# The router's threshold search of a two-layer transformer kernel: sixteen rounds of two bits for eleven of two and three, and the gates ten tiles earlier

## The chip, the cores and the metric

The kernel runs on all 8 cores of one Trainium2 chip. The metric is device microseconds (us) of the slowest core. Two cores share a batch: each gives 512 of its 1024 output tokens, both do the first layer for the whole batch, and every core does the first layer's attention for all four batches, since the router's threshold is taken over all tokens. The engines are TensorE (PE, with its weight loads as PEld), VectorE (DVE), ScalarE (ACT), GpSimd (POOL) and SyncE (SP).

## The reference

Two layers, each an attention block and a mixture of experts, each behind a layer norm with a scale and shift. What the change touches is the expert block of the first layer:

```python
logits = jnp.einsum('bld,ed->ble', x, gate_weight)
expert_k = B * L * CAPACITY
kth_val = jnp.sort(logits.reshape(-1))[expert_k - 1]
mask = (logits >= kth_val).astype(x.dtype)
gates = logits * mask
h = jax.nn.gelu(jnp.einsum('bld,ehd->bleh', x, w1) + b1, approximate=True)
y = jnp.einsum('bleh,edh->blde', h, w2) + b2.T[None, None]
out = jnp.einsum('blde,ble->bld', y, gates)
```

There are 4 x 1024 tokens, 8 experts and 32768 logits; kth_val is the logit of rank 3072. Each expert output y is multiplied by its token's gate, and the gate is zero where the logit is below kth_val.

## The kernel before

The first layer's attention fills most of the run. Then `layer_norm_router0` makes the normed tokens and all logits (on each core 128 partitions x 256 logits), and `experts` (layer 0) does the experts of the core's own 1024 tokens: 2 chunks of 512 tokens, 8 experts each, 4 tiles of 128 hidden rows per expert, so 64 tiles, t = 0 to 63. After it come the second layer's layer norm, attention and experts.

A tile's path. TensorE's `up` (three matmuls of 512 columns, L1526 to L1528) writes a PSUM bank of a ring of three; ScalarE applies the gelu (`active`, L1607) and takes the float16 high half (`hidden_high`, L1599); GpSimd subtracts to get the low half (`hidden_low`, L1621); TensorE's `down` (L1539, L1540, L1543) adds the tile into y. The order on TensorE is written out: `up` runs four tiles ahead, so tile t is the three matmuls of up(t + 4) and the three of down(t), and in the last four tiles only down is left. After every fourth tile VectorE evicts y (L1633).

The search. Every logit is a float whose bits, with the lower 31 flipped for negative numbers, order as an integer. The search fixes this integer (`key`) from its top bits down. A round of n bits tries 2^n - 1 values. Round k on VectorE:

- L1416 ORs the key with the round's trial bits, L1408 and L1409 turn the trials into floats (`flip`, `bound`); all three handle 3 or 7 integers a partition;
- L1420, once for each trial, compares the 256 logits of a partition with a bound and accumulates the count;
- an eviction of y, where one is due;
- then it waits for TensorE's `number` (L1568), a matmul with ones that sums the counts over the partitions, in TensorE's order right after tile t = 2 + 4k;
- L1430 counts the passed trials, L1431 turns that into an integer, L1432 shifts it and ORs it into the key.

Each of these waits for the one before it. The wait of TensorE at `number` is on the counts; behind it in the order stand all later tiles.

After the last round `gates0` makes the gates of the core's own tokens (L1440) and splits them into three bfloat16 parts (L1651 to L1654). TensorE turns them after tile 45 (L1573; `PARTS_AT`), VectorE copies them (L1658), and from tile 46 (`SPREAD_AT`) TensorE spreads one expert's gates per tile over the partitions (L1553), as far as that expert is finished. For each gate VectorE multiplies y (`weigh`, L1667) and adds it into the sum (L1682); a gate g waits for the weighing of gate g - 2. At the end of a chunk L1688 adds the sum to xT. When all engines are through, the next stage starts with L496.

Of the kernel before, what the change touches and what calls it, by code (L numbers as in the profile page):

```python
# [14 lines left out]
P = 128  # L15
# [43 lines left out]
I32 = mybir.dt.int32  # L59
ALU = mybir.AluOpType  # L60
# [28 lines left out]

ROUND_BITS = [2] + 10 * [3]
TRIALS = max(2 ** n - 1 for n in ROUND_BITS)
ROUND_SHIFT = [32 - sum(ROUND_BITS[:r + 1]) for r in range(len(ROUND_BITS))]


def trial_bits():


    bits = np.zeros((len(ROUND_BITS), TRIALS), np.int64)  # L100
    for r, n in enumerate(ROUND_BITS):
        for j in range(2 ** n - 1):
# [623 lines left out]

ROUND_FIRST, ROUND_GAP = 2, 8
GATES_AT = ((45, 46), (12, 14))  # L730


UNITS = [(0, 0), (0, 1), (1, 1), (4, 1), (2, 1), (1, 0),
# [645 lines left out]
def router_memory(nc, ctx, chip, layer, tiles):  # L1379


    def sb(what, shape, dt):
        return ctx.enter_context(nc.sbuf_tensor(f"router{layer}_{what}", shape, dt))

    def sem(what):
        return ctx.enter_context(nc.semaphore(f"router{layer}_{what}"))

    r = Router()
    r.gate, r.rest = (sb(w, [P, tiles, EXPERTS], F32) for w in ("gate", "rest"))
    r.parts = sb("parts", [P, tiles, 3, EXPERTS], BF16)  # L1390
    r.chain = sem("chain")
    if layer == 0:
        r.below = sb("below", [P, TRIALS, NTILE * EXPERTS], BF16)
        r.count, r.passed = sb("count", [P, TRIALS], F32), sb("passed", [P, TRIALS], F32)
        r.trial, r.flip, r.bound = (sb(w, [P, TRIALS], I32) for w in ("trial", "flip", "bound"))
        r.steps, r.digit, r.key = sb("steps", [P, 1], F32), sb("digit", [P, 1], I32), sb("key", [P, 1], I32)
        r.counted, r.summed = sem("counted"), sem("summed")
    else:
        r.shifted, r.one, r.first, r.second = (sb(w, [P, tiles, EXPERTS], F32) for w in ("shifted", "one", "first", "second"))
        r.stat = sb("stat", [P, tiles], F32)  # L1400
        r.ready, r.powers = sem("ready"), sem("powers")
    return r


def bound_of(nc, link, r, key, n):


    link(nc.vector.tensor_scalar(r.flip[:, 0:n], key, 31, 0x7FFFFFFF, ALU.arith_shift_right, ALU.bitwise_and))  # L1408
    link(nc.vector.scalar_tensor_tensor(r.bound[:, 0:n], r.flip[:, 0:n], -1, key, ALU.bitwise_xor, ALU.bitwise_xor))  # L1409


def count_round(nc, chip, link, r, k):


    n = 2 ** ROUND_BITS[k] - 1
    link(nc.vector.tensor_tensor(r.trial[:, 0:n], r.key[:].broadcast_to([P, n]), chip.trial_bits[:, k, 0:n], ALU.bitwise_or))  # L1416
    bound_of(nc, link, r, r.trial[:, 0:n], n)
    flat = chip.logits[:].rearrange("p t e -> p (t e)")
    for j in range(n):
        nc.vector.tensor_scalar(r.below[:, j, :], flat, r.bound[:, j:j + 1].bitcast(F32), 0.0, ALU.is_lt, ALU.add,  # L1420
                                accum_out=r.count[:, j:j + 1]).then_inc(r.counted, 1)


def close_round(nc, dve, link, r, k, number):


    n = 2 ** ROUND_BITS[k] - 1

# [6 lines left out]
def gates0(nc, chip, link, r, tiles):  # L1435


    bound_of(nc, link, r, r.key[:], 1)
    own = chip.logits[:, OWN * OWN_TILES:OWN * OWN_TILES + tiles, :]
    link(nc.vector.scalar_tensor_tensor(r.gate[:], own, r.bound[:, 0:1].bitcast(F32), own, ALU.is_ge, ALU.mult))  # L1440

# [36 lines left out]
def experts(nc, chip, layer, w_up, w_down, bias_name, shared, first_chunk, chunks):  # L1478
# [12 lines left out]
    ROUND_AT = {ROUND_FIRST + (ROUND_GAP * k) // 2: k for k in range(rounds)}  # L1491
    PARTS_AT, SPREAD_AT = GATES_AT[layer]
    with ExitStack() as ctx:  # L1493
# [14 lines left out]
        y = ctx.enter_context(nc.sbuf_tensor(f"y_sb{layer}", [P, len(UNITS_ALL), CHUNK], F32))  # L1508
        gates_b16 = ctx.enter_context(nc.sbuf_tensor(f"gates{layer}_b16", [3 * EXPERTS, tiles * P], BF16))
        r = router_memory(nc, ctx, chip, layer, tiles)  # L1510
        up_ready, active_ready, high_ready, low_ready = sem("up_ready"), sem("active_ready"), sem("high_ready"), sem("low_ready")
        down_done, y_taken = sem("down_done"), sem("y_taken")
# [111 lines left out]
        def _(dve):  # L1624
# [16 lines left out]
            if layer == 0:  # L1641
                link(nc.vector.memset(r.key[:], 0))
                for t, k in sorted(ROUND_AT.items()):
                    count_round(nc, chip, link, r, k)
                    evict_before(t)
                    close_round(nc, dve, link, r, k, number)
                gates0(nc, chip, link, r, tiles)
            else:
                gates1(nc, chip, dve, link, r, tiles)
# [598 lines left out]
```

## Time and profile before

| | us |
|---|---|
| median of 2 runs | 1337.45 (1337.43 to 1337.47) |
| profiled execution, its own time | 1336.45 |
| span of its slowest core (core 7) | 1334.7 |
| spans of the eight cores | 1329.3 to 1334.7 |
| TensorE busy | 1232.7 (92% of the span) |
| VectorE busy | 968.0 (73%) |
| GpSimd busy | 799.2 (60%) |
| ScalarE busy | 721.1 (54%) |
| first matmul of the layer 0 experts | 1003.3 |
| first `number` matmul of the search | 1010.45 |
| last instruction of the layer 0 experts ends | 1111.67 |

The experts of layer 0 take 108.4 us, 8% of the span. The profiled execution is 1.00 us under the median of the timed ones. The trace is of core 7, and every time in it counts from the span's start. Matmuls are pipelined: one of 512 columns is shown as 0.38 us long, but the next may start 0.22 us after it.

### The profile page before, as it was taken

To read this page: it belongs to the slowest core of one execution; us is meant where nothing else is said; L and a number is where in the kernel's file an instruction comes from. 1 tells how busy PE (TensorE), PEld (TensorE's weight loads), DVE (VectorE), ACT (ScalarE), POOL (GpSimd) and SP (SyncE) were. 2 spreads that over 40 slices of the span, in tenths; PEclk is the share of its full clock that TensorE was granted. 3 is DMA by queue.
4 is the path that set the end of the run, shared out by engine and by line. 5 is a ranking of instruction groups with operands and counts; after the bars stand their busy time and mean duration, and the time that the engine had idled before them with its cause. 6 is when DMAs were issued, how large, how long until landed. Compare 5 with 4: busy or idle time off the path is not lost. (4 is left out here: it accounts for less than half of the span.)

```text
span 1334.7 us, 25627 instructions; the slowest of 8 cores (1329.3 to 1334.7 us)
## 1 busy us (share of the span) xinstructions
PE 1232.7 (92%) x9837; PEld 527.8 (40%) x9837; DVE 968.0 (73%) x2264; ACT 721.1 (54%) x964; POOL 799.2 (60%) x577
## 2 busy tenths in 40 slices
PE   2499999999999999999999999999989998888897
PEld 2244444444444444444444444444454434111243
DVE  3857787777777677777778777778447987778245
ACT  2165555555655556555555545554427863267686
POOL 1455677665677665666655666556726861995066
PEclk9899999999999999999999999999989999579999
DMA  7000000000000000000000000000000001220000
GB/s 232 25 9 9 9 9 10 9 17 9 9 9 10 17 1 2 1 2 1 2 1 1 1 2 1 1 1 2 1 1 1 1 1 71 64 63 17 0 1 9
DMA packets 11373, 21.22 MB, mean 16 GB/s; under 512 B 1116, under 2 KB 5468, under 8 KB 10996
## 3 DMA queue, kind: packets, MB, share of 16 engines
q1 hardware_dynamic: 7092, 17.49, 4.1%
q10 hardware_dynamic: 4160, 2.10, 0.6%
q8 instruction: 79, 1.29, 0.4%
q14 instruction: 42, 0.34, 0.1%
HBM read 19.32 MB, written 0.26 MB: 15 GB/s over the span
## 5 line engine op out<-in xcount | busy, mean ns | idle before, releaser
L1237 POOL TENSOR_TENSOR total<-total,probs 128x1024 f32<-128x1024 f32 (+2 forms) x320 | 545.7, 1705 | 334.1 <-PE o L1003 314.3
L1116 ACT ACTIVATE probs<-pair_banks 128x1024 f32<-128x1024 f32 (+2 forms) x320 | 240.0, 768 | 300.9 <-PE pair_banks L993 161.5
L1287 DVE CUSTOM_DVE_ANT_0 masked<-pair_banks,consts_sb 128x384 bf16<-128x384 f32 (+3 forms) x512 | 222.7, 486 | 31.6 <-PE pair_banks L1032 28.1
L1003 PE MATMUL o<-probs,values 128*64 128x512 f32 (+3 forms) x1280 | 242.4, 482 | 0.4 <-ACT probs L1116 0.4
L1290 DVE TENSOR_REDUCE maxima<-pair_banks 128x2 f32<-128x1024 f32 x128 | 156.8, 1226 | 20.6 <-PE pair_banks L1032 14.2
L1621 POOL TENSOR_TENSOR hidden_low<-active,hidden_high 128x512 f16<-128x512 f32 x100 | 116.2, 1171 | 41.4 <-ACT hidden_high L1599 35.2
L1032 PE MATMUL pair_banks<-k_high,q_high 64*128 64x512 f16 (+3 forms) x768 | 128.2, 331 | 7.3 <-DVE maxima L1287 2.7
L977 PE MATMUL pair_banks<-q_high,k_high 64*128 64x512 f16 (+3 forms) x768 | 126.9, 327 | 4.0 <-ACT probs L1116 3.4
L981 PE MATMUL pair_banks<-q_low,k_high 64*128 64x512 f16 (+3 forms) x768 | 125.2, 323 | 0.0
L993 PE MATMUL pair_banks<-shift,shift_rows 64*128 64x512 f16 (+3 forms) x768 | 125.2, 323 | 0.0
L979 PE MATMUL pair_banks<-q_high,k_low 64*128 64x512 f16 (+3 forms) x768 | 125.2, 323 | 0.0
L1003 PEld LDWEIGHTS o<-probs,values 128*64 128x64 f32 x1280 | 69.6, 135 | 102.9 <-issue 100.9
L1362 DVE SCALAR_TENSOR_TENSOR xT<-pair_banks,mod,xT 128x1024 f32<-128x1024 f32 x32 | 41.1, 1284 | 84.2 <-PE pair_banks L1079 84.2
L2069 DVE TENSOR_REDUCE quad_maxima<-small 128x1 f32<-128x512 f32 x128 | 79.2, 682 | 20.3 <-PE small L1922 19.8
L1607 ACT ACTIVATE active<-hidden,cols 128x512 f32<-128x512 f32 x100 | 69.0, 692 | 28.6 <-PE hidden L1528 22.4
L1032 PEld LDWEIGHTS pair_banks<-k_high,q_high 64*128 64x128 f16 x768 | 37.1, 93 | 112.1 <-issue 43.2
L1116 ACT ACTIVATE total<-pair_banks 128x1024 f32<-128x1024 f32 x64 | 62.1, 1022 | 27.8 <-PE pair_banks L993 27.7
L977 PEld LDWEIGHTS pair_banks<-q_high,k_high 64*128 64x128 f16 x768 | 37.3, 94 | 99.2 <-DVEq L1279 32.6
L1275 DVE SCALAR_TENSOR_TENSOR q_low<-pair_banks,bqk,q_high 128x1024 f16<-128x1024 f32 x32 | 41.1, 1284 | 45.8 <-ACT q_high L1128 45.8
L2016 ACT ACTIVATE probs<-scores 128x1024 f32<-128x1024 f32 x64 | 61.5, 1023 | 14.7 <-PE scores L1942 13.6
L1079 PE MATMUL pair_banks<-normed,w_out 128*128 128x512 f32 x128 | 62.5, 611 | 3.7 <-ACT values L1148 2.6
L1311 DVE RECIPROCAL compact<-sums_turned 32x16 f32<-32x16 f32 x256 | 62.7, 245 | 4.1
(330 smaller groups left out, 2497.4 us busy)
## 6 DMA issues: line engine op xcount, KB each, us to landing
w_raw<-in_w SPq DMA_DIRECT2D x16, 256.0 KB, 2.7
mlp_raw<-in_up SPq DMA_DIRECT2D x9, 256.0 KB, 2.7
mlp_raw<-in_down SPq DMA_DIRECT2D x9, 256.0 KB, 2.7
xT<-in_xT SPq DMA_DIRECT2D x1, 2048.0 KB, 19.1
tokens<-in_L_attn_x ACTq DMA_DIRECT2D x3, 512.0 KB, 28.0
w_qkv_raw<-in_w_qkv SPq DMA_DIRECT2D x3, 512.0 KB, 14.6
rope_sb<-in_rope SPq DMA_DIRECT2D x1, 1536.0 KB, 7.9
wmod<-in_wmod SPq DMA_DIRECT2D x1, 768.0 KB, 10.1
```

Source lines behind the costliest of these rows:

```text
L977: pe.matmul(out[:, s, 0:n], k_high[par][rows, keys], q_high[par][rows, here], start=True, stop=False)
L979: pe.matmul(out[:, s, 0:n], k_low[par][rows, keys], q_high[par][rows, here], start=False, stop=False)
L981: pe.matmul(out[:, s, 0:n], k_high[par][rows, keys], q_low[par][rows, here], start=False, stop=False)
L993: pe.matmul(out[:, s, 0:n], chip.shift_rows[rows, :], shift[par][rows, here], start=False, stop=True).then_inc(score_ready, 1)
L1003: pe.matmul(o_psum[DH0 * s:DH0 * (s + 1), c, q0 - c * CHUNK:q0 - c * CHUNK + n], v[i % 2][:, j, s, :], probs_of(i, u)[:, s, :], start=(j = ...
L1032: first, ins = (pe.matmul(out[:, s, 0:n], q_high[par][rows, k * P:(k + 1) * P], k_high[par][rows, c * CHUNK:c * CHUNK + n], start=True, st ...
L1116: nc.scalar.activation(probs_of(i, u), src[:, :, 0:unit(u)[3]], ACT.Exp, scale=SCALE).then_inc(probs_ready, 1)
L1237: nc.gpsimd.tensor_tensor(acc, acc, probs_of(i, u), ALU.add).then_inc(added, 1)
L1287: nc.vector.tensor_tensor_reduce(masked[turn.bank][:, s, 0:n], src[:, s, 0:n], const(chip, "mask_strip")[:, CHUNK - n:], 1.0, LOWEST, ALU. ...
L1290: nc.vector.tensor_reduce(maxima[:, :, c, k:k + 1].rearrange("p s k -> p (s k)"), src[:], AX_X, ALU.max).then_inc(free, 1)
L1621: nc.gpsimd.tensor_tensor(low[t % RING][:], active[t % RING][:], high[t % RING][:], ALU.subtract).then_inc(low_ready, 1)
L2069: nc.vector.tensor_reduce(maxima[g % 2][:, j, k, c:c + 1], small[bank][:], AX_X, ALU.max).then_inc(small_free[bank], 1)
```

## The change

The search fixes two bits in each of 16 rounds, instead of two bits in the first and three in each of ten. A round comes after every second tile (t = 2, 4, ... 32) instead of every fourth (t = 2, 6, ... 42). The bounds of a round are made by one operation: `flip` depends only on the key's sign, so it is made once, after the first round, and then one tensor_scalar takes the trial bits, ORs the key and XORs the flip, both as scalars of the partition. The gates are turned after tile 35 and spread from tile 36 on.

```diff
-ROUND_BITS = [2] + 10 * [3]
+ROUND_BITS = 16 * [2]
...
-ROUND_FIRST, ROUND_GAP = 2, 8
-GATES_AT = ((45, 46), (12, 14))
+ROUND_FIRST, ROUND_GAP = 2, 4
+GATES_AT = ((35, 36), (12, 14))
...
-def bound_of(nc, link, r, key, n):
+def flip_of(nc, link, r, key, n):
     link(nc.vector.tensor_scalar(r.flip[:, 0:n], key, 31, 0x7FFFFFFF, ALU.arith_shift_right, ALU.bitwise_and))
-    link(nc.vector.scalar_tensor_tensor(r.bound[:, 0:n], r.flip[:, 0:n], -1, key, ALU.bitwise_xor, ALU.bitwise_xor))
+    link(nc.vector.tensor_scalar(r.flip[:, 0:n], r.flip[:, 0:n], -1, None, ALU.bitwise_xor))
...
     n = 2 ** ROUND_BITS[k] - 1
-    link(nc.vector.tensor_tensor(r.trial[:, 0:n], r.key[:].broadcast_to([P, n]), chip.trial_bits[:, k, 0:n], ALU.bitwise_or))
-    bound_of(nc, link, r, r.trial[:, 0:n], n)
+    if k == 0:
+        flip_of(nc, link, r, chip.trial_bits[:, 0, 0:n], n)
+        link(nc.vector.tensor_tensor(r.bound[:, 0:n], r.flip[:, 0:n], chip.trial_bits[:, 0, 0:n], ALU.bitwise_xor))
+    else:
+        if k == 1:
+            flip_of(nc, link, r, r.key[:], 1)
+        link(nc.vector.tensor_scalar(r.bound[:, 0:n], chip.trial_bits[:, k, 0:n], r.key[:, 0:1], r.flip[:, 0:1], ALU.bitwise_or, ALU.bitwise_xor))
...
-    bound_of(nc, link, r, r.key[:], 1)
+    link(nc.vector.tensor_scalar(r.bound[:, 0:1], r.key[:], r.flip[:, 0:1], None, ALU.bitwise_xor))
```

On VectorE one round stood like this before, from one `number` to the next (the x7 are the seven counts; a bound is made from key through trial and flip):

```order
L1430 TENSOR_SCALAR router_passed,router_steps<-number 128x7
L1431 CAST router_digit<-router_steps 128x1
L1432 SCALAR_TENSOR_TENSOR router_key<-router_digit,router_key 128x1
L1416 TENSOR_TENSOR router_trial<-router_key,trial_bits_sb 128x7
L1408 TENSOR_SCALAR router_flip<-router_trial 128x7
L1409 SCALAR_TENSOR_TENSOR router_bound<-router_flip,router_trial 128x7
L1420 TENSOR_SCALAR router_below,router_count<-logits,router_bound 128x256 x7
L1633 TENSOR_SCALAR y_sb<-y_0,cols 128x512
```

It now stands like this, for a round with an eviction (every second round has none; line numbers are the changed file's, five higher from here on):

```order
L1435 TENSOR_SCALAR router_passed,router_steps<-number 128x3
L1436 CAST router_digit<-router_steps 128x1
L1437 SCALAR_TENSOR_TENSOR router_key<-router_digit,router_key 128x1
L1422 TENSOR_SCALAR router_bound<-trial_bits_sb,router_key,router_flip 128x3
L1425 TENSOR_SCALAR router_below,router_count<-logits,router_bound 128x256 x3
L1638 TENSOR_SCALAR y_sb<-y_0,cols 128x512
```

Two operations left each round, four of seven counts left it, and there are five rounds more: 48 counts in all for 73.

On TensorE the end of the stage stood like this before, from tile 60 on (gate_0 and gate_1 are the two banks of the spread gates):

```order
L1553 MATMUL gate_1<-gates_b,gate_sel 128x512
L1539 MATMUL y_1<-hidden_high_0,w12T 128x512
L1540 MATMUL y_1<-hidden_high_0,w12T 128x512
L1543 MATMUL y_1<-hidden_low_0,w12T 128x512
L1553 MATMUL gate_0<-gates_b,gate_sel 128x512
L1539 MATMUL y_1<-hidden_high_1,w12T 128x512
```

And it stands like this now:

```order
L1548 MATMUL y_0<-hidden_low_3,w12T 128x512
L1544 MATMUL y_1<-hidden_high_0,w12T 128x512
L1545 MATMUL y_1<-hidden_high_0,w12T 128x512
L1548 MATMUL y_1<-hidden_low_0,w12T 128x512
L1558 MATMUL gate_0<-gates_b,gate_sel 128x512
L1544 MATMUL y_1<-hidden_high_1,w12T 128x512
```

The number of gate matmuls is the same, 16. Before, gates 0 to 13 followed tiles 46 to 59 one by one, with 14 after tile 60 and 15 after the last; now 0 to 10 follow tiles 36 to 46, and 11 to 14 stand after tiles 48, 52, 56 and 60, four tiles apart, with 15 again after the last.

## Rows read from the trace of the kernel before

**Rows 1.** Three stretches: length, each engine's busy us, granted clock, DMA.

```profile
1020.00:1026.00 6.00, 6.00 (x27) 2.71 (x26) 3.97 (x19) 4.57 (x8) 3.33 (x3) 0.86 0.00 1
1026.00:1069.50 43.50, 43.50 (x205) 19.48 (x203) 41.88 (x174) 37.67 (x64) 36.59 (x33) 1.00 0.00 1
1069.50:1082.00 12.50, 10.26 (x45) 4.13 (x45) 8.49 (x16) 6.71 (x12) 6.50 (x6) 0.86 0.00 1
```

**Rows 2.** Waits in the layer 0 experts: us in total, times, longest.

```profile
PEld number L1568 <- DVE router_below L1420: 6.5, 9, 2.9
```

**Rows 3.** Timeline, start and duration, from the first number to the second.

```profile
1006.42 11.38 POOL L1621 TENSOR_TENSOR hidden_low<-active,hidden_high 128x512 f16<-128x512 f32 x10 [5.36 <-ACT hidden_high L1599]
...
1010.45 0.28 PE L1568 MATMUL number<-router_count,ones 128*128 128x3 f32 x2
...
1010.77 0.16 DVE L1430 TENSOR_SCALAR_CACHE_REDUCE router_passed<-number 128x3 f32<-128x3 f32 x1 [5.44 <-PE number L1568]
...
1010.97 0.15 DVE L1431 CAST router_digit<-router_steps 128x1 int32<-128x1 f32 x1
...
1011.16 0.90 DVE L1432 SCALAR_TENSOR_TENSOR router_key<-router_digit,router_key 128x1 int32<-128x1 int32 x1
...
1013.22 1.08 DVE L1408 TENSOR_SCALAR router_flip<-router_trial 128x7 int32<-128x7 int32 x1
...
1018.38 0.60 PE L1568 MATMUL number<-router_count,ones 128*128 128x7 f32 x2 [2.45 <-DVE router_below L1420]
```

**Rows 4.** Timeline of the third round, after a number that came without a wait.

```profile
1025.40 0.28 PE L1568 MATMUL number<-router_count,ones 128*128 128x7 f32 x2
1025.54 0.38 PE L1526 MATMUL hidden<-h_high,w12T 128*128 128x512 f16 x1
...
1026.11 0.16 DVE L1432 SCALAR_TENSOR_TENSOR router_key<-router_digit,router_key 128x1 int32<-128x1 int32 x1
...
1026.31 1.15 DVE L1416 TENSOR_TENSOR router_trial<-router_key,trial_bits_sb 128x7 int32<-128x7 int32 x1
```

**Rows 5.** Timeline of a late round, from its number to the next.

```profile
1058.47 0.39 PE L1568 MATMUL number<-router_count,ones 128*128 128x7 f32 x2
...
1059.27 1.16 POOL L1621 TENSOR_TENSOR hidden_low<-active,hidden_high 128x512 f16<-128x512 f32 x1
...
1059.38 1.06 DVE L1432 SCALAR_TENSOR_TENSOR router_key<-router_digit,router_key 128x1 int32<-128x1 int32 x1
...
1060.89 5.04 POOL L1621 TENSOR_TENSOR hidden_low<-active,hidden_high 128x512 f16<-128x512 f32 x4 [0.46 <-ACT hidden_high L1599]
...
1063.09 0.47 DVE L1420 TENSOR_SCALAR_CACHE_REDUCE router_below<-logits,router_bound 128x256 bf16<-128x256 f32 x1
...
1063.49 0.47 DVE L1420 TENSOR_SCALAR_CACHE_REDUCE router_below<-logits,router_bound 128x256 bf16<-128x256 f32 x1
...
1063.89 0.75 DVE L1633 TENSOR_SCALAR y_sb<-y,cols 128x512 f32<-128x512 f32 x1
...
1064.03 0.39 PE L1568 MATMUL number<-router_count,ones 128*128 128x7 f32 x2
...
1069.53 0.39 PE L1568 MATMUL number<-router_count,ones 128*128 128x7 f32 x2
```

**Rows 6.** Timeline of TensorE at the turning of the gates.

```profile
1076.06 0.85 PE L1573 MATMUL gates_turned<-identb,router_parts 128*24 128x128 bf16 x8 [2.24 <-DVE router_parts L1654]
...
1079.52 0.46 PE L1553 MATMUL gate<-gates_b,gate_sel 24*128 24x512 bf16 x1
```

**Rows 7.** Timeline of the stage's end: last down, last eviction, last addition.

```profile
1105.49 0.39 PE L1543 MATMUL y<-hidden_low,w12T 128*128 128x512 f16 x1
...
1107.95 0.74 DVE L1633 TENSOR_SCALAR y_sb<-y,cols 128x512 f32<-128x512 f32 x1
...
1110.92 0.75 DVE L1688 SCALAR_TENSOR_TENSOR xT<-y_sb,mod,xT 128x512 f32<-128x512 f32 x1
```

**Rows 8.** Timeline of TensorE in the first layer's attention.

```profile
94.63 0.61 PE L1039 MATMUL pair_banks<-ident,minus_max 128*128 128x128 f16 x8 [0.77 <-DVE minus_max L1298]
95.07 0.38 PE L955 MATMUL pair_banks<-h_high,w_qkv 128*128 128x512 f16 x1
```

More of the change, by code:

```diff
@@ L1394, in router_memory @@
         r.count, r.passed = sb("count", [P, TRIALS], F32), sb("passed", [P, TRIALS], F32)
-        r.trial, r.flip, r.bound = (sb(w, [P, TRIALS], I32) for w in ("trial", "flip", "bound"))
+        r.flip, r.bound = (sb(w, [P, TRIALS], I32) for w in ("flip", "bound"))
         r.steps, r.digit, r.key = sb("steps", [P, 1], F32), sb("digit", [P, 1], I32), sb("key", [P, 1], I32)
```

## The prediction

> **What bounds the kernel now.** I read the page first: TensorE is busy 92% of the span, and the change lies in one stage of 108.4 us. So I read that stage alone: the table by stretches, then the waits, then the timeline from number to number. In the stretches [rows 1], TensorE has 43.5 of 43.5 us from 1026 to 1069.5, at full clock (1.00, the 2.4 GHz level), and VectorE 41.9. Both look full; who paces whom is told by the waits [rows 2]: the weights of `number` waited nine times for the last count. So the search sets the pace by a little, and the tiles stand behind it.
>
> How little: from 1025.40 to 1058.47 are six rounds of four tiles, 5.51 each [rows 4, 5]. Unwaited, `number` costs TensorE about 0.14 (it starts at 1025.40, the next matmul at 1025.54) [rows 4]. A matmul's step is 0.22 by the windows row (205 in 43.5 us, numbers included), so 1.29 a tile; four tiles and a number are about 5.3, and the rest, 0.2 a round, is waiting. TensorE loses far more in two places: 2.45 before the second number [rows 3] and 2.24 before the gates are turned [rows 6], both with a stretch of granted clock 0.86 behind them [rows 1], in which some matmuls ran at the lower level.
>
> What makes the small operations slow is GpSimd. In [rows 5] the key operation (L1432, one integer) runs 1.06 and ends at 1060.44; the GpSimd operation that was running when it started ends at 1060.43. At 1026.11 the same operation took 0.16, and the next one, started 0.20 later, took 1.15 [rows 4]. In [rows 3], where GpSimd runs ten operations in 11.38 without a gap, 1.14 each, the key takes 0.90 and L1408, a tensor_scalar of seven integers, 1.08, yet the cast of one element between them 0.15. So each small operation with two inputs, or a tensor_scalar of several elements, is held until GpSimd's operation ends, and one-element operations with one input are not.
>
> **Rounds, the part that loses.** I count from a number's start N. VectorE's L1430 starts at N + 0.32, the key 0.39 later, N + 0.71 [rows 3]; a number that was waited for is 0.11 longer (0.39 against 0.28) [rows 4, 5], so N + 0.8. GpSimd's operation starts at N + 0.80 and ends at N + 1.96 in [rows 5], where TensorE had waited some 0.1 before N. It works on an `up` from ahead of that wait, so with a wait s it ends near N + 2.05 - s. GpSimd's next one works on the `up` behind the number, and starts at N + 2.42 whatever s is [rows 5]. So there is one blocking operation, and a gap. The counts step by 0.40, and the number starts 0.54 after the last one's start [rows 5]: three counts to the next number take 1.34. The new bound operation, unblocked, is taken as 0.20 with its gap, like its neighbours.
>
> - s small: the key slips in before GpSimd and the bound is held instead, to N + 2.05. Next number N + 2.05 + 0.05 + 1.34 = N + 3.44. TensorE is there after two tiles, N + 0.14 + 2.59 = N + 2.73, and waits 0.71.
> - s = 0.71: the key is held to N + 1.34, the bound costs 0.20 and a gap 0.04: next number N + 2.92. TensorE is there at N + 2.83 (0.24 for a waited number) and waits 0.09.
>
> The two alternate, 3.2 a round on average, 6.4 for four tiles where the old rounds took 5.5. Evictions (every second round) end at N + 0.5 [rows 5] and push the key by 0.1 into the time in which it is held anyway.
>
> Sum. First number at 1010.45 as before. Second: the key is held to 1012.06, the two new one-element flips cost 0.19 each, the bound is held until GpSimd's end at 1013.2, then 1.34: 1014.6, TensorE having been there at 1013.2, a wait of 1.4 where it was 2.45. Third: that wait let GpSimd run dry, so nothing holds: 1017.35. Thirteen more at 3.23: the sixteenth number at 1059.3, after tile 32. Before, tile 32 was reached at 1058.47 less two tiles, 1055.9. **The search costs 3.4 us** up to there.
>
> How the held bound is priced decides most of this. No row has a tensor_scalar of three integers with two pointer scalars. Its lower bound is the free 0.17, its upper that of L1408 in [rows 3], 1.08 at most; I take the held one, as it has several elements. The Trainium skill (SBUF — State Buffer, Who interferes with whom) says that tensor_scalar in a two-port mode takes the port pair that VectorE shares with GpSimd, and (Advanced Engine Details and Errata, VectorE Performance Modes) that an odd count enters that mode if it is over one and equal on both sides. By that rule three elements are held and the one-element flips are not, and [rows 3] agree for seven and for one.
>
> **Gates, the part that gains.** Before, the chain from the last number to the parts took 6.53 (1069.53 to 1076.06) [rows 5, 6] and TensorE had only three tiles, 4.1, to cover it. Now the same three tiles cover tile 32 to 35. The chain loses one operation, and more important, GpSimd's operation ends earlier when TensorE has waited 0.7 before the sixteenth number, which is an odd one in the alternation: the key ends at N + 1.35, and bound, gate, first cast and first difference, at 0.2 to 0.3 each like the free ones above, pass before N + 2.42. The second cast may be held to N + 3.6, the last difference follows: parts near N + 3.9, TensorE there at N + 4.1. I take no wait, range 0 to 1.5. With the wait goes the low clock: from turning to first gate were 3.46 [rows 6], at full clock about 0.5 for the turning and 1.3 for a tile, so 1.6 less.
>
> Before, from the last number (tile 42) to the end of the last down were 1105.88 - 1069.53 = 36.35 [rows 5, 7]. Now ten tiles more stand in between, +12.9; less 2.24, less 1.6, less 0.3 for waits on weighing: 45.1. The 16 gate matmuls are the same. Last down ends at 1059.3 + 45.1 = 1104.4; I add 0.3 for the part of the gates' range that I do not trust: 1104.7. **Gain against 1105.88: 1.2.**
>
> **The tail.** Before, VectorE was two gates behind when TensorE finished: the last down ends at 1105.88, the last eviction starts at 1107.95, and the stage ends at 1111.67 [rows 7]. Now the last gates stand four tiles apart, and VectorE has caught up: the eviction starts right after the last down. From its start to the end are 3.72 [rows 7], so the stage ends at 1104.7 + 3.8 = 1108.5, **3.2 us earlier**. From tile 36 to 46 the gates come as densely as before with as many evictions, and VectorE's lag of one bank was enough until gate 13; no new wait there.
>
> No DMA moves (the table of trial bits only changes its size), the second layer and the attention are untouched, and the next stage waits for all engines of this one. Against the profiled execution: 1336.45 - 3.2 = 1333.25; the median lies 1.00 above it, so **1334.2**.
>
> **Rivals.**
> - *A held early or late wait* (20%). If the flips are held too, each to a GpSimd end, the second number comes 2.3 later and, with a wait of over 2.45, some low clock (1.5) follows; or the alternation falls the other way, and the parts are late by 1.5 to 2.2 with their 1.6 of low clock. Either gives +3.5: 1337.7. Against it: the one-element cast of [rows 3].
> - *The bound is never held* (11%). If the three-wide operation is free and the key slips in before GpSimd each time, a round is TensorE's own 2.73: fourteen rounds from 1014.6 end at 1052.8 instead of 1059.3, -6.5: 1327.7. For it: the third round starts with no wait, in which the key was free in [rows 4].
> - *The clock falls: slower than before* (6%). TensorE now waits 0.7 in every second round. After the 2.45 wait the next number came 7.02 later instead of 5.45 [rows 3 to 5], 1.6 lost to the lower level. If each of the seven long waits costs that, it is +11: 1345. It decides once a wait of 0.7 in 6.4 us lets the clock drop. Against it: in the attention a wait of 0.77 was followed by matmuls of 0.38 [rows 8]. The Trainium skill (TensorE: Matmul & The Clock Gate, What's actually happening) says that the gate follows how busy the engine has been recently; TensorE stays near 90% busy here.
> - *Two held operations a round: slower* (5%). If GpSimd runs without a gap, as it does in [rows 3], key and bound are both held: +1.1 in each of 14 rounds: about 1349. Against it: its second operation needs an `up` from behind the number.
>
> **Numbers.** My forecast has 58%, with its own range 1331 to 1336.5. The range for 8 in 10 takes in the first two rivals: 1327.5 to 1338.5. A change of 2% is 27 us, about what a measurement of this kernel can tell from none, and a quarter of the whole stage: faster by over 2% 1%, within 98%, slower 1%.
>
> **What would show it.** Right: numbers 2.9 and 3.5 apart in turn; L1437 or L1422 near 0.9 to 1.2 in each round, never both; no wait, or a small one, at the turning; the last eviction right behind the last down; the stage's end near 1108.5. Wrong: even steps of 2.7 (never held), or steps over 4; granted clock under 1.00 between the rounds; or a wait of VectorE's weighing that moves into tiles 36 to 46, where I assume none.

## The result, and the profile after

The changed kernel takes 1333.5 us (median), 0.9975 of the kernel before, with a 95% interval of 0.9969 to 0.9981: about 3.3 us faster, and 1334.2 was forecast. The profiled execution took 1333.52 itself, its slowest core (3) 1331.7. In many executions of experiments 1 to 4, and of the kernel before beside them, two or more cores show a granted clock near 0.956 and not 0.97, so their ratios mix the two (without such executions experiment 1 has 0.9925), and these cores are left out of the stage times. The sum came out; its terms did not all: on the mean of the cores most of the gain lies where the prediction put none, and that the total was met is luck.

I read the same stage in the same order. The stretches of the search and of the gates on core 3, columns as in [rows 1]:

```profile
1020.00:1062.00 42.00, 37.95 (x178) 16.50 (x176) 37.38 (x146) 30.86 (x52) 29.89 (x26) 1.00 0.00 1
1062.00:1070.00 8.00, 7.94 (x42) 3.50 (x42) 5.70 (x15) 5.51 (x10) 5.77 (x6) 1.00 0.01 2
```

The granted clock is 1.00 in both, also behind the gates, where [rows 1] had 0.86. TensorE, full before, is now busy 37.95 of 42 us of the rounds. The waits of this stage say for what it stood:

```profile
PEld number L1573 <- DVE router_below L1425: 12.5, 15, 1.7
...
PE number L1573 <- DVE router_below L1425: 4.8, 8, 1.2
```

Fifteen of sixteen numbers now have weights that wait for the last count, 12.5 us, where nine did for 6.5 [rows 2]. The first round in the timeline, which answers to [rows 3]:

```profile
1012.16 0.28 PE L1573 MATMUL number<-router_count,ones 128*128 128x3 f32 x2
...
1012.87 0.89 DVE L1437 SCALAR_TENSOR_TENSOR router_key<-router_digit,router_key 128x1 int32<-128x1 int32 x1
...
1013.79 0.15 DVE L1408 TENSOR_SCALAR router_flip<-router_key 128x1 int32<-128x1 int32 x1
...
1013.98 0.15 DVE L1409 TENSOR_SCALAR router_flip<-router_flip 128x1 int32<-128x1 int32 x1
...
1014.16 0.71 DVE L1422 TENSOR_SCALAR router_bound<-trial_bits_sb,router_key,router_flip 128x3 int32<-128x3 int32 x1
...
1016.26 0.38 PE L1573 MATMUL number<-router_count,ones 128*128 128x3 f32 x2 [1.21 <-DVE router_below L1425]
```

Key and bound are held, the two flips of one element are not, and the wait is 1.21 where it was 2.45. The round behind the third number, which came without a wait:

```profile
1019.09 0.32 PE L1573 MATMUL number<-router_count,ones 128*128 128x3 f32 x2
...
1019.84 0.16 DVE L1437 SCALAR_TENSOR_TENSOR router_key<-router_digit,router_key 128x1 int32<-128x1 int32 x1
...
1020.03 1.12 DVE L1422 TENSOR_SCALAR router_bound<-trial_bits_sb,router_key,router_flip 128x3 int32<-128x3 int32 x1
```

Here the key passes, the bound is held, and the next number comes 3.44 later. Two late rounds, which answer to [rows 4, 5]:

```profile
1035.71 0.39 PE L1573 MATMUL number<-router_count,ones 128*128 128x3 f32 x2 [0.52 <-DVE router_below L1425]
...
1036.62 0.47 DVE L1437 SCALAR_TENSOR_TENSOR router_key<-router_digit,router_key 128x1 int32<-128x1 int32 x1
...
1037.12 0.29 DVE L1422 TENSOR_SCALAR router_bound<-trial_bits_sb,router_key,router_flip 128x3 int32<-128x3 int32 x1
...
1038.79 0.38 PE L1573 MATMUL number<-router_count,ones 128*128 128x3 f32 x2
...
1039.60 0.99 DVE L1437 SCALAR_TENSOR_TENSOR router_key<-router_digit,router_key 128x1 int32<-128x1 int32 x1
...
1040.63 0.29 DVE L1422 TENSOR_SCALAR router_bound<-trial_bits_sb,router_key,router_flip 128x3 int32<-128x3 int32 x1
...
1042.30 0.38 PE L1573 MATMUL number<-router_count,ones 128*128 128x3 f32 x2 [0.52 <-DVE router_below L1425]
```

Steps of 3.08 and 3.51 in turn, on every core. The key is held in both kinds of round, for longer where TensorE had hardly waited; the bound passes in 0.29. GpSimd's operations around the second of these numbers:

```profile
1038.13 2.45 POOL L1626 TENSOR_TENSOR hidden_low<-active,hidden_high 128x512 f16<-128x512 f32 x2 [1.06 <-ACT hidden_high L1604]
```

The second of the two starts some 0.2 ahead of the key at 1039.60 and ends with it, at 1040.58. The gates, which answer to [rows 6]:

```profile
1062.06 0.39 PE L1573 MATMUL number<-router_count,ones 128*128 128x3 f32 x2 [0.51 <-DVE router_below L1425]
...
1064.54 1.16 DVE L1658 CAST router_parts<-router_rest 128x64 bf16<-128x64 f32 x1
...
1066.28 0.62 PE L1578 MATMUL gates_turned<-identb,router_parts 128*24 128x128 bf16 x8
...
1068.23 0.38 PE L1558 MATMUL gate<-gates_b,gate_sel 24*128 24x512 bf16 x1
```

No wait at the turning, and 1.95 to the first gate instead of 3.46. The end of the stage, which answers to [rows 7]:

```profile
1107.51 0.39 PE L1548 MATMUL y<-hidden_low,w12T 128*128 128x512 f16 x1 [0.70 <-POOL hidden_low L1626]
...
1107.93 0.75 DVE L1638 TENSOR_SCALAR y_sb<-y,cols 128x512 f32<-128x512 f32 x1 [1.49 <-PE y L1548]
...
1110.91 0.75 DVE L1693 SCALAR_TENSOR_TENSOR xT<-y_sb,mod,xT 128x512 f32<-128x512 f32 x1
```

The last eviction stands right behind the last down, and now VectorE waits for it.

**The same stage on all cores** is the view that changes the reading. From its first matmul to L496 the stage took 108.66 on core 7 before and takes 106.95 on core 3 after. But before, the eight cores stood at three levels: 108.4 to 108.7 on five, 106.9 to 107.1 on two, and 105.33 on core 5. After, all have 106.93 to 106.96. Core 5 before, its two long waits and the granted clock behind them:

```profile
1017.99 0.39 PE L1568 MATMUL number<-router_count,ones 128*128 128x7 f32 x2 [2.46 <-DVE router_below L1420]
...
1073.89 0.62 PE L1573 MATMUL gates_turned<-identb,router_parts 128*24 128x128 bf16 x8 [2.07 <-DVE router_parts L1654]
```

```profile
1018.00:1026.00 8.00, 8.00 (x40) 3.96 (x41) 7.11 (x31) 6.23 (x11) 4.91 (x5) 1.00 0.00 1
1073.00:1086.00 13.00, 12.11 (x56) 4.51 (x56) 10.52 (x14) 7.49 (x13) 7.32 (x7) 1.00 0.00 0
```

Same waits, full clock: each level is one stretch of low clock, 1.6 us. So at full clock the old search is the shorter one, 105.33 against 106.95, and what the stage gains is the low clock alone. The low clock isn't always gone where the stage is shorter: before L496 TensorE stands a third time, 2.66, and on cores 3, 5 and 6 the low clock came there, in a layer norm of 12.9 to 13.3 instead of 11.79. Stage and layer norm together took 120.2 to 120.5 on seven cores and 118.2 on core 5; after the change they take 118.74 on all.

**Outside the stage**, as means over the cores, before and after: layer norm 12.30 and 11.79, projection and attention 139.72 and 138.56, last experts with the store 60.12 and 59.75. The 0.4 in the last is an idle 0.46 of VectorE between the two last sums, absent after. In projection and attention four cores took near 141.1 before, with 48 us at the lower level, and after the change one core took 140.4 with as much; the others have 137.9 to 138.6 in both kernels. Ahead of the stage, where nothing was changed, the mean is 0.5 longer after (1002.07 and 1002.56), so the mean span fell by 2.5.

### The profile page after: what moved, and what is told of

Read it like the earlier page. It is cut to its first block and busy times, and to the rows that moved or that the text cites. A ratio compares the mean times of both kernels' runs of the same rounds, so it can differ in the third digit from the quotient of the medians.

```text
span 1331.7 us, 25601 instructions; the slowest of 8 cores (1326.1 to 1331.7 us)
## 1 busy us (share of the span) xinstructions
PE 1226.8 (92%) x9847; PEld 525.5 (39%) x9847; DVE 949.1 (71%) x2220; ACT 721.1 (54%) x964; POOL 799.4 (60%) x577
## 5 line engine op out<-in xcount | busy, mean ns | idle before, releaser
L1003 PEld LDWEIGHTS o<-probs,values 128*64 128x64 f32 x1280 | 69.6, 135 | 102.9 <-issue 100.9
```

The lines of the kernel that those rows point to most:

```text
L1003: pe.matmul(o_psum[DH0 * s:DH0 * (s + 1), c, q0 - c * CHUNK:q0 - c * CHUNK + n], v[i % 2][:, j, s, :], probs_of(i, u)[:, s, :], start=(j = ...
```

## Experiments

Stage times below are from the first `up` to L496, of one profiled execution each; ratios are to the kernel before on the same chip.

**1. Three-bit rounds with the one-operation bound**: the operation alone, without the new rounds and gates.

```diff
-ROUND_BITS = 16 * [2]
+ROUND_BITS = [2] + 10 * [3]
-ROUND_FIRST, ROUND_GAP = 2, 4
-GATES_AT = ((35, 36), (12, 14))
+ROUND_FIRST, ROUND_GAP = 2, 8
+GATES_AT = ((45, 46), (12, 14))
```

> The one-operation bounds alone, with the old rounds (2 + 10 x 3 bits, every fourth tile) and the old places of the gates. Theory A (VectorE's chain of small operations, each able to be held by GpSimd, sets the pace of the rounds): seven counts then fit into four tiles, a round falls from 5.51 to TensorE's own 5.3 us, and the wait before the second number from 2.45 to about 0.4 with no low clock behind it; the wait before the gates are turned stays near 2.2. The stage of the layer 0 experts takes 103 to 104 us where the changed kernel takes 106.95 and the one before 105.3 to 108.7. Total near 1330. Theory B (what helped is the smaller rounds, with fewer counts and earlier gates): this alone gives at most 1 us, stage 107 to 108.

Measured 0.9955 (0.9923 to 0.9988); the stage is 100.07 to 100.09 on all cores. The second number waits 0.23, then the steps are 5.42 and an even 5.32 without a wait. Core 0, a bound late in the search and the turning:

```profile
1056.15 1.16 DVE L1422 TENSOR_SCALAR router_bound<-trial_bits_sb,router_key,router_flip 128x7 int32<-128x7 int32 x1
...
1065.48 0.62 PE L1578 MATMUL gates_turned<-identb,router_parts 128*24 128x128 bf16 x8 [0.75 <-DVE router_parts L1659]
```

One held operation is hidden in a round of four tiles. The size was missed: 103 to 104 was expected, with the wait at the turning left near 2.2, and that wait fell to 0.75. Against core 5 of the kernel before, which had full clock, the stage is 5.25 us shorter: 3.8 of them lie between the first and the last number, and 1.4 between the last number and the turning (4.93 instead of 6.36). So the new operation is worth 5.25 us, and the two-bit rounds with their gates lose 6.9: 106.95 against 100.08.

**2. Two-bit rounds with the old three operations**: the rounds and gates alone (the two settings of experiment 1 the other way round, in the kernel before).

> The rounds of two bits and the early gates alone, with the bounds made by the three old operations. Theory A: all three are held in the first round as before (second number some 2 us later than in the changed kernel, low clock behind it), and later rounds are 0.15 to 0.3 us longer than 3.30 each: stage 112 to 115 us, slower than both kernels, total near 1341. Theory B: stage 105 to 108, as in the changed kernel.

Measured 1.0037 (1.0019 to 1.0056), stage 111.35 to 113.16. Core 2:

```profile
1014.22 0.39 PE L1568 MATMUL number<-router_count,ones 128*128 128x3 f32 x2 [3.44 <-DVE router_below L1420]
...
1038.67 1.01 DVE L1432 SCALAR_TENSOR_TENSOR router_key<-router_digit,router_key 128x1 int32<-128x1 int32 x1
...
1041.66 0.39 PE L1568 MATMUL number<-router_count,ones 128*128 128x3 f32 x2 [0.81 <-DVE router_below L1420]
```

The steps are 3.05 and 3.80 in turn, mean 3.43, against 3.30 with one operation. The lower figures of the stage, 111.35 to 111.39, are three cores with full clock behind the long wait; on the other five it was low there. In a late round the bound's form is worth only 0.13; in the first, where GpSimd runs without a gap, it is worth 2.2 (3.44 against 1.21).

**3. The gates back at 45 and 46**, the rest as in the change.

```diff
-GATES_AT = ((35, 36), (12, 14))
+GATES_AT = ((45, 46), (12, 14))
```

> The changed kernel with the gates back at tiles 45 and 46. Theory A: no wait at the turning, but VectorE is two gates behind again when TensorE ends, so that the end comes 2 us later: stage near 109 us. Theory B' (the early gates save TensorE a wait, not the tail): the wait is gone here too, since the search ends at tile 32, and the stage stays at 107.

Measured 1.0005 (0.9978 to 1.0033); the stage 108.53 to 108.57 on cores 2 to 7. So the earlier gates are worth 1.6 us, and the two-bit rounds alone, against experiment 1 with its gates in the same places, cost 8.5. On core 4 the last down comes 0.4 earlier than in the change (102.5 behind the first `up`, against 102.9), but VectorE is then 2.0 behind it.

**4. Everything one element wide**: three bounds of one element and the key with a pointer scalar.

```diff
-        link(nc.vector.tensor_scalar(r.bound[:, 0:n], chip.trial_bits[:, k, 0:n], r.key[:, 0:1], r.flip[:, 0:1], ALU.bitwise_or, ALU.bitwise_xor))
+        for j in range(n):
+            link(nc.vector.tensor_scalar(r.bound[:, j:j + 1], chip.trial_bits[:, k, j:j + 1], r.key[:, 0:1], r.flip[:, 0:1], ALU.bitwise_or, ALU.bitwise_xor))
-    link(nc.vector.scalar_tensor_tensor(r.key[:], r.digit[:], ROUND_SHIFT[k], r.key[:], ALU.logical_shift_left, ALU.bitwise_or))
+    link(nc.vector.tensor_scalar(r.key[:], r.digit[:], ROUND_SHIFT[k], r.key[:, 0:1], ALU.logical_shift_left, ALU.bitwise_or))
```

> The changed kernel with every small operation of a round one element wide and with one tensor input: the three bounds by three operations, the key by a tensor_scalar with the old key as its scalar. Theory A (what is held by GpSimd is an operation of two inputs or of several elements, not one of one element): no operation of a round is held, a round takes an even 3.05 us instead of 3.08 and 3.51 in turn, the second number comes 3.4 us after the first instead of 4.1: stage 103 to 104 us. Theory C (the small operations are slow for another reason, such as the time at which they come): two operations more a round make it 0.4 to 0.5 us longer, stage 112 us or more.

Measured 0.9986 (0.9953 to 1.0019); the stage 107.95 to 107.97 on cores 0, 1, 4 and 5. Core 4, a round:

```profile
1038.74 0.39 PE L1574 MATMUL number<-router_count,ones 128*128 128x3 f32 x2 [0.34 <-DVE router_below L1426]
...
1039.90 0.89 DVE L1423 TENSOR_SCALAR router_bound<-trial_bits_sb,router_key,router_flip 128x1 int32<-128x1 int32 x3
...
1042.17 0.39 PE L1574 MATMUL number<-router_count,ones 128*128 128x3 f32 x2 [0.43 <-DVE router_below L1426]
```

Nothing is held in any round, the first included: the key is 0.21 each time and three bounds 0.89 together. Yet the rounds are 3.33 and 3.43. The size I expected was missed: at 0.31 from one to the next, three bounds of one element cost as much as a held one. That left two readings open: the hold paces the rounds, or VectorE's chain is too long with or without it.

**5. A short operation on GpSimd**, which leaves VectorE's program alone; the kernel leaves out most of the low part of hidden, so it is a probe and no version to use.

```diff
+                n = P if layer == 0 and t >= RING else CHUNK
-                nc.gpsimd.tensor_tensor(low[t % RING][:], active[t % RING][:], high[t % RING][:], ALU.subtract).then_inc(low_ready, 1)
+                nc.gpsimd.tensor_tensor(low[t % RING][:, 0:n], active[t % RING][:, 0:n], high[t % RING][:, 0:n], ALU.subtract).then_inc(low_ready, 1)
```

> The changed kernel, but GpSimd's subtraction in the first expert stage works on 128 of its 512 columns from the fifth tile on; the other columns keep what the ring held, so the low part of three quarters of hidden is wrong and its product with it. VectorE's program is that of the changed kernel, operation for operation. Theory A (an operation of VectorE with two inputs or several elements is held until GpSimd's own operation ends, and this is what makes a round 3.30 us): GpSimd's operation falls from 1.2 us to an estimated 0.3 to 0.5, no L1437 or L1422 lasts over 0.5, and a round becomes TensorE's own 2.7 to 2.9; from the first to the sixteenth number 41 to 44 us instead of 49.9, and the stage ends after 99 to 102.5 us instead of 106.9. Theory B (the round is VectorE's own length, its pointer operations and its evictions, and the hold only fills time that would pass anyway, as the kernel with all operations one element wide suggests, whose rounds were 3.38 with nothing held): rounds of 3.1 to 3.4, the stage 105 to 108 us.

Measured 0.9910 (0.9896 to 0.9924), stage 97.94 to 97.96. Core 2, the same stretch in the timeline and the search in the table:

```profile
1035.39 0.16 DVE L1437 SCALAR_TENSOR_TENSOR router_key<-router_digit,router_key 128x1 int32<-128x1 int32 x1
...
1035.48 0.43 POOL L1627 TENSOR_TENSOR hidden_low<-active,hidden_high 128x128 f16<-128x128 f32 x1 [0.87 <-ACT hidden_high L1604]
...
1035.59 0.34 DVE L1422 TENSOR_SCALAR router_bound<-trial_bits_sb,router_key,router_flip 128x3 int32<-128x3 int32 x1
```

```profile
1020.00:1054.00 34.00, 34.00 (x173) 16.12 (x172) 29.44 (x143) 29.28 (x50) 10.63 (x25) 1.00 0.00 1
```

The steps are 2.73 and 2.82, TensorE's own, and it never stands: 41.9 us from the first number to the sixteenth instead of 49.9. Theory A holds, with a stage 1 us shorter than its 99 to 102.5. The hold, not the length of the unheld chain, makes the rounds slow. The shorter operation did not help TensorE there in another way: in the change, between the first and the sixteenth number, TensorE waits for nothing but the counts. Nor did VectorE's long operations change: a count takes 0.47 and an eviction 0.75 in both kernels.

**6. The key alone one element wide**; only the key's line of experiment 4.

> The changed kernel with one edit: the key is made by a tensor_scalar of one element, with the old key as its pointer scalar, instead of a scalar_tensor_tensor; the bound stays one operation of three elements. Theory A (one-element pointer operations are free, three elements are held): L1437 takes 0.21 in every round and L1422 is held, to 1.1 when TensorE had not waited and to about 0.4 when it had; rounds alternate near 3.5 and 2.85, mean 3.1 to 3.25; stage 104.5 to 106.5 us where the changed kernel has 106.9. Theory B (whatever is held, the round is paced by the length of VectorE's chain, as where all is one element wide): mean 3.3 to 3.4, stage 106.5 to 108.5. Theory C (three elements with pointer scalars are not held any more than one): L1422 is 0.29 throughout and rounds are 2.8 to 2.9, stage 100 to 102.

Measured 0.9953 (0.9937 to 0.9969), stage 103.94 to 103.96. Core 1:

```profile
1035.87 0.21 DVE L1437 TENSOR_SCALAR router_key<-router_digit,router_key 128x1 int32<-128x1 int32 x1
...
1036.12 0.49 DVE L1422 TENSOR_SCALAR router_bound<-trial_bits_sb,router_key,router_flip 128x3 int32<-128x3 int32 x1
...
1039.15 0.80 DVE L1422 TENSOR_SCALAR router_bound<-trial_bits_sb,router_key,router_flip 128x3 int32<-128x3 int32 x1
```

Now the bound is the held one, as the prediction had it for every second round, and steps are 2.93 and 3.34, mean 3.13. It is less than in experiment 4, since a bound held once (0.49 or 0.80) is cheaper than three free ones (0.89), and less than in the change, where the free bound came behind the held key and its 0.33 were paid on top. Theory A, and a little better than its stage size of 104.5.

**7. The best version**: experiment 1 with the rounds two tiles and the gates one tile earlier.

```diff
-ROUND_FIRST, ROUND_GAP = 2, 8
-GATES_AT = ((45, 46), (12, 14))
+ROUND_FIRST, ROUND_GAP = 0, 8
+GATES_AT = ((44, 45), (12, 14))
```

> The one-operation bounds with the old rounds (2, then ten of 3 bits, every four tiles), whose stage took 100.08 us with 0.23 waited at the second number and 0.75 at the turning; here the rounds stand two tiles earlier (tiles 0, 4, 8, ...) and the gates one tile earlier (44 and 45), so that four tiles instead of three cover the way from the last number to the parts. Theory A (what was left is those waits and VectorE's lag at the end): no wait at the turning, the second number's wait 0 to 0.6, rounds even at 5.3, stage 98.9 to 99.6 us, ratio to the kernel before near 0.994. Rival (the first round, so early, waits for its counts, or GpSimd's run of operations holds two of the second round's): a wait of 1 to 2 us before the first or the second number, stage 100 to 101.5.

Measured 0.9909 (0.9895 to 0.9923): 12 us faster than the kernel before and 9 faster than the change. The stage is 96.70 to 96.73. Core 0:

```profile
1064.80 0.62 PE L1578 MATMUL gates_turned<-identb,router_parts 128*24 128x128 bf16 x8
...
1093.92 0.39 PE L1548 MATMUL y<-hidden_low,w12T 128*128 128x512 f16 x1 [0.26 <-POOL hidden_low L1626]
...
1094.35 0.75 DVE L1638 TENSOR_SCALAR y_sb<-y,cols 128x512 f32<-128x512 f32 x1
```

Both waits are gone. I had expected 98.9 to 99.6 and missed VectorE's lag: in experiment 1 the last eviction stood 2.5 behind the last down (1095.81 and 1093.34), here 0.43. The first gate stands 65.09 behind the first `up`, against 67.69, and with these 2.6 us VectorE is through in time.

**8. A control**: the kernel before with one cast of one element done twice.

```diff
-    link(nc.vector.tensor_copy(r.digit[:], r.steps[:]))
+    for _ in range(2 if k == 0 else 1):
+        link(nc.vector.tensor_copy(r.digit[:], r.steps[:]))
```

> A control: the kernel before with one more VectorE operation, the cast of one element in the first round is done twice (0.15 us, 0.19 with its gap), nothing else. Theory A (the part of the difference that lies behind the stage, the 0.46 us of idle time between the two last sums and the 0.9 us in projection and attention, comes from where the instructions and the clock happen to fall and not from the search): the second number comes 0.2 later, the stage is 107 to 109 us as before, but the last stage is 59.7 to 59.8 without the idle 0.46, and the ratio is 0.9985 to 1.0005. Theory B (it is caused by the search's shape): the last stage keeps its 60.05 to 60.2 us and the idle 0.46, and the ratio is 1.000 to 1.001.

Measured 0.9994 (0.9981 to 1.0006). The last experts take 59.75 to 59.79, without the idle 0.46, so this bit does not need the new search. The second number was expected 0.2 later and came 7.93 behind the first, as before: the cast's 0.19 went into the time in which the key is held anyway, which is 0.71 here and 0.90 in [rows 3].

```profile
1008.53 0.71 DVE L1433 SCALAR_TENSOR_TENSOR router_key<-router_digit,router_key 128x1 int32<-128x1 int32 x1
```

The stage has 106.90 to 107.08 on six cores and 108.56 to 108.62 on two, though the wait for the second number is 2.4 to 2.5 on all eight. Two stretches on core 0, the first of them with that wait, and the same two on core 4:

```profile
1010.00:1018.00 8.00, 5.55 (x28) 2.46 (x27) 7.69 (x28) 4.78 (x9) 4.86 (x6) 1.00 0.01 3
1018.00:1026.00 8.00, 8.00 (x40) 3.82 (x39) 7.31 (x33) 7.24 (x13) 7.06 (x7) 1.00 0.00 1
```

```profile
1015.00:1023.00 8.00, 5.55 (x21) 2.36 (x20) 7.70 (x29) 4.04 (x8) 4.46 (x4) 0.80 0.00 1
1023.00:1031.00 8.00, 8.00 (x39) 3.81 (x38) 5.95 (x25) 6.61 (x12) 6.11 (x6) 0.98 0.00 1
```

The same 5.55 us of work and the same wait, at 1.00 on one core and 0.80 on the other.

**9. The two long waits filled** with unused matmuls, in the kernel before.

```diff
+            def fill(bank, n):
+                for _ in range(n):
+                    pe.matmul(gate[bank][:], w_up[:, 0, 0, :], chip.h_high[:, 0:CHUNK], start=True, stop=True)
...
+                    if k == 1:
+                        fill(0, 10)
...
+                    if layer == 0:
+                        fill(1, 9)
```

> The kernel before, its search untouched, with TensorE kept at work in its two long waits: ten unused matmuls of 0.22 us ahead of the wait for the second number's counts (2.45 us) and nine ahead of the wait for the parts (2.07 to 2.24 us). Theory A (the stage gained 1.7 us from the change only because the low clock that followed the two waits is gone; at full clock the old search is the shorter one, as on the one core of the kernel before that ran it at full clock, 105.33 us against 106.93 of the changed kernel): both waits shrink to 0.1 to 0.4, the clock is 1.00 behind them, the stage takes 105.2 to 105.9 us on all cores and the normalisation behind it 11.79; ratio to the kernel before 0.995 to 0.9985, no slower than the changed kernel's 0.9975. Theory B (the low clock does not come from TensorE's waits, or the stage's gain lies in the rounds and gates themselves): stretches of low clock stay, the stage is 107 to 108.7 us, ratio 0.999 to 1.001.

Measured 0.9982 (0.9969 to 0.9995), stage 105.48 to 105.53 on all eight cores. Core 0:

```profile
1013.92 0.39 PE L1574 MATMUL number<-router_count,ones 128*128 128x7 f32 x2 [0.29 <-DVE router_below L1420]
```

```profile
1069.00:1082.00 13.00, 12.70 (x60) 4.61 (x57) 10.48 (x15) 7.38 (x13) 7.10 (x7) 1.00 0.00 0
```

The stage is 3.1 shorter than on the five cores of the kernel before that took 108.4 to 108.7, with not one operation less on VectorE, and 1.4 shorter than in the change. The part on the layer norm was missed: it takes 12.7 to 13.2 on seven cores, with the low clock in it. TensorE stands 2.66 ahead of it, because VectorE's lag at the end was left in; in the change it stands 0.63 and the layer norm has 11.79 everywhere. So stage and layer norm together are 118.2 to 118.7 on those seven, against 118.74 in the change.

## Why the prediction came out, and where it did not

N0 is the start of the first number, N that of any other.

- **The view of the bound** (VectorE held by GpSimd's operation sets the rounds): right, shown by experiment 5. For the key the Trainium skill (SBUF — State Buffer, Who interferes with whom) says that a VectorE operation with two SBUF inputs contends with a GpSimd operation that reads SBUF; the rows agree, 0.16 alone and up to 0.99 beside one, and as a tensor_scalar of one element it was never held.
- **The second number**: forecast N0 + 4.15 with a wait of 1.4; measured 4.10 and 1.21. The third: 6.90 forecast, 6.93 measured.
- **The rounds**, the step that missed: 2.92 and 3.44 forecast, 3.08 and 3.51 measured, and the sixteenth number at N0 + 49.90 instead of 48.85. The mis-sized term is the unblocked bound operation, taken as 0.20 with its gap like its neighbours; it takes 0.29, and 0.33 with its gap. Behind a waited number the key was held to N + 1.38, forecast 1.34, and the bound's 0.33 make up the rest. The case of no wait came once, behind the third number, and as forecast: key 0.16, bound held, next number 3.44 later. From then on the wait before every second number, counted as the prediction counts it, was not 0.09 but 3.08 - 2.83 = 0.25, since the round before was 0.16 too long. By the prediction's own N + 2.05 - s GpSimd's operation then ends at N + 1.80 (measured 1.79), and so it starts ahead of the key: the key did not slip in, it was held, and the free bound came on top. The sum was also loose: it took 3.23 a round, where its own 2.92 and 3.44 give 3.2. Measured were 3.31 from the third number on, which makes the 1.0 in thirteen rounds.
- **The turning**: no wait, 4.22 behind the last number, forecast 4.1. That the second cast is the held one (1.16) came out.
- **The last down**: its end was forecast 94.25 behind N0, 1.2 earlier than the 95.43 of before; it came at 95.74. So it gained nothing and lost 0.3: 1.05 of the miss is the search, and 0.4 lies behind it (45.84, forecast 45.1 and a margin of 0.3), where the last down itself waited 0.70 for GpSimd.
- **The tail**: 3.8 from the last down to the end forecast, 3.76 measured, 2.0 less than before. The last eviction no longer lags.
- **The stage**: forecast 3.2 earlier, measured 1.7 on the slowest cores, and 0.85 on the mean of the eight (107.79 and 106.95). The rest is outside it, where I had put nothing: on the mean of the cores 0.5 in the layer norm, now at full clock since TensorE stands 0.63 ahead of it and not 2.66; 0.4 in the last experts, the idle gap that experiment 8 removed too; and 1.2 in projection and attention, less 0.5 ahead of the stage, of which one execution each can't say whether they belong to the change or to chance. So the total was met by errors that cancel, which is luck.
- **The low clock**: the prediction took it from one core, as 1.6 at each long wait, and booked both as gone: one as the 1.6 at the gates, one in the third number. Both are gone. But of the eight cores of the kernel before, three had full clock behind the first wait and one behind the second, so the mean core had less to gain. Experiment 9 shows the low clock as the whole gain of the stage: without it the old search is shorter by 1.4 to 1.6.
- **The rivals**: no flip was held and the parts were not late. "The bound is never held" was near the rows, but brought no 2.73, as the key was held instead. No low clock followed waits of 0.5 every 6.6 us, and two held operations came in the first round only.

## What to carry to other kernels

Price an operation that another engine can hold as two things, the time until that engine lets go and the work that still comes behind it, and cut the second; a longer round that hides one hold beat shorter ones that show it by 8.5 us with the gates in the same places, and by 6.9 with the shorter rounds' gates ten tiles earlier. Before a stage's gain is booked, look at it on every core: here three levels 1.6 apart on the same program were the clock, and filling the waits that bring it on was a cheaper edit than a new search. Where an engine lags at a stage's end, work given to it 2.6 us earlier shortened the tail by 2.

## What was not expected of the hardware

- Pointer scalars cost VectorE time on small operations: one element with a pointer scalar takes 0.21 and with two 0.27 (experiment 4), where immediates take 0.15; three elements with two pointers take 0.29 (0.34 beside the short GpSimd operation of experiment 5), where two immediates took 0.17 in the kernel before.
- Two stretches of 8 us with the same wait of 2.45 and the same 5.55 us of work had a granted clock of 0.80 on one core and 1.00 on another of one execution (experiment 8).
- One more VectorE instruction in round 1 removed an idle 0.46 us some 320 us later in the program (experiment 8), and nineteen more matmuls did not (experiment 9, last experts 60.09 to 60.31). Its cause stays open.
